# A message-passing layer on one core: hot rows over 64 rows in pairs, adjacency transposes one slot sooner

## The chip, the core and the metric

The kernel runs on one core of one Trainium2 chip. The metric is the device time of one execution in microseconds. Before the change it is 662.72 us, the median of 3 runs (662.59 to 663.58). The core has TensorE (PE, with its weight loads as PEld), VectorE (DVE), ScalarE (ACT), GpSimd (POOL) and SyncE (SP, which only issues DMAs here). Each has its own queue of instructions and runs it in order; they meet through semaphores.

## The reference

There are 32 graphs of 256 nodes with 64 features, and an adjacency matrix of zeros and ones for each. The layer (PNA) computes a message for each pair of nodes, reduces the messages over the neighbours in four ways, scales them by the degree and mixes them:

```python
h_mod = x_i @ W_pre[:64] + x_j @ W_pre[64:] + b_pre      # for each pair (i, j)
mean = sum_j adj * h_mod / deg;  std = sqrt(relu(sum_j adj * h_mod**2 / deg - mean**2) + 1e-5)
mx = max over neighbours of h_mod;  mn = min over neighbours of h_mod
m = [mean, mx, mn, std]
out = [x, m, m * log(deg + 1) / 4.86, m * 4.86 / log(deg + 1)] @ W_post + b_post
result = layernorm(x + out)                               # over the 64 features
```

As x_i's part is the same for all neighbours of i, the maximum over j needs only q_j = x_j @ W_pre[64:]; the minimum is the maximum of -q_j, and both are held side by side as 128 channels.

## The kernel before

**The maximum over neighbours** is made with look-ups. The 256 nodes are cut into 52 groups of 5 nodes. For each group a table holds, for each of the 32 subsets of its nodes, the maximum of q over that subset, for 128 channels. For a node i, the group's neighbours of i are one of these subsets, so the maximum over all neighbours is the maximum of 52 table entries. The entry is picked by a matmul of the table with a one-hot column ("hot rows"). As each table value is split into two parts (`parts`: a rounded one and the rest), a group has 64 rows, and two groups fill the 128 rows of the array. So there are R = 26 rows of tables, 13 for each half of the nodes.

- `hot_rows` (PE, L346): a matmul of a constant `sign` matrix with the 0/1 `mask` of neighbours gives a number per subset that exceeds 0 only for the right subset; `hot_copy` (ACT, L485) turns it into 0 or 1 with Relu and a bias. Each of the 26 rows r is one bf16 matmul of all 128 mask rows with 256 columns; only 10 of the nodes matter to it. A fill is two rows. It goes to one of the two tiles ps_hot0 and ps_hot1 in turn, and PE waits for the copy two fills back.
- `table_step` (DVE, L602) builds the table in 6 steps from ps_b, where `q_rows` (PE, L332) put q; `table_parts` (POOL, L773) splits it, once for each half of the groups, by a cast (L778) and a subtraction (L780). `table_transposes` (PE, L353) bring four rows at a time into ps_a, in 7 slots; `tableT_copy` (ACT, L492) takes them out. PE waits for the copy before, as ps_a is one tile.
- `look_up` (PE, L379): 4 matmuls of 64 rows and 256 columns for each fill, two for each row r, into ps_main0 or ps_main1 in turn. The first of 13 is copied to `acc` by ACT (`start_acc`, L518); DVE takes the maximum of the others into `acc` (`take_round`, L615, 12 per graph). Look-up f waits for round f-2.
- `fold` (DVE, L624) reduces `acc` in two instructions (`folded`, then `best`).

**The rest**: `adj_transposes` (PE, L314) into ps_a and `adjT_copy` (ACT, L465), the mask from it (`neighbours`, POOL, L748); `x_transposes`, `pq_nodes` into ps_a and `pq_copy`; `neighbour_sums` (PE, L367) into ps_b and `uv_copy`; nine instructions of statistics on POOL, and `std_root` on ACT; `ms_transposes` into ps_b and `msT_copy` (ACT, L512); `z_nodes` (PE, L406), `z_copy`, `scaled_sum` (POOL), and the norm: `square_sums`, `norm_root` (ACT), `norm_inverse` (DVE), `normalise` (POOL), and the store.

**Order.** The work is a software pipeline over five stages, P, Q, M, Z, Y. In step s, graph s is in P (its transposes, q, table), s-1 in Q (sums, statistics, hot rows, table transposes), s-2 in M (look-ups and rounds), s-3 in Z (fold, output matmuls), s-4 in Y (norm, store). There are 36 steps. On PE, ACT and DVE a step is cut into 13 slots (`for f in range(FILLS)`), and each engine's `one_step` (L423, L558, L702) says by hand which items stand in which slot and in which order. Look-up f opens slot f on PE. The table transposes are in slots 4 and 6 to 11 (T_SLOTS), the table steps in slots 6 to 11. Before the change hot rows stand in every slot, adjacency transposes of graph s in slot 0, the fold in slots 0 and 1. POOL has a list of its own per step (L811). SP loads graph b (a wait for the adjacency transposes two graphs back, then one for the x transposes) and then stores graph b-6.

Semaphores count up over the whole run; `wait(eng, s, value)` (L213) is a wait for a count. DVE also sums the degrees of four chunks of graphs in steps 0 and 1; POOL does the other four in steps 2 to 5 with a tree of additions (`degree_tree`, L801).

## Time and profile before

| what | value |
|---|---|
| median of 3 runs | 662.72 us |
| the profiled execution's own time | 663.17 us |
| its span, first to last instruction | 661.4 us |
| mean granted TensorE clock | 0.942 of full speed |
| busy: PE, PEld | 589.8 us, 419.9 us |
| busy: DVE, ACT, POOL | 596.8 us, 520.1 us, 457.2 us |

Busy time is the time in which an engine had at least one instruction in work. The granted clock is a share of 2.4 GHz. Matmuls overlap, so the distance between the starts of two items says more of their price than the length of one.

### The profile page before, as it was taken

To read this page: it belongs to the slowest core of one execution; us is meant where nothing else is said; L and a number is where in the kernel's file an instruction comes from. 1 tells how busy PE (TensorE), PEld (TensorE's weight loads), DVE (VectorE), ACT (ScalarE), POOL (GpSimd) and SP (SyncE) were. 2 spreads that over 40 slices of the span, in tenths; PEclk is the share of its full clock that TensorE was granted. 3 is DMA by queue.
4 is the path that set the end of the run, shared out by engine and by line. 5 is a ranking of instruction groups with operands and counts; after the bars stand their busy time and mean duration, and the time that the engine had idled before them with its cause. 6 is when DMAs were issued, how large, how long until landed. Compare 5 with 4: busy or idle time off the path is not lost.

```text
span 661.4 us, 13468 instructions
## 1 busy us (share of the span) xinstructions
PE 589.8 (89%) x4419; PEld 419.9 (63%) x4419; DVE 596.8 (90%) x713; ACT 520.1 (79%) x1130; POOL 457.2 (69%) x625
## 2 busy tenths in 40 slices
PE   4789899988999999999999999999999999999874
PEld 2456676666676666666666666666666666667653
DVE  2797989989999999999999999999999999999984
ACT  3657878888888888888888888888888888888831
POOL 3954898975687677666787676667876776668711
PEclk9665999979999999999999999999999999999975
DMA  7540202000000000000000000000010000000000
GB/s 231 180 149 17 68 21 88 26 21 9 21 24 26 25 25 25 22 14 15 26 25 25 25 26 25 21 6 25 25 26 26 25 25 21 9 2 5 5 5 12
DMA packets 20119, 23.12 MB, mean 35 GB/s; under 512 B 3412, under 2 KB 11732, under 8 KB 20052
## 3 DMA queue, kind: packets, MB, share of 16 engines
q1 hardware_dynamic: 20052, 22.26, 11.2%
q8 instruction: 38, 0.62, 0.4%
q14 instruction: 29, 0.24, 0.1%
HBM read 20.15 MB, written 2.10 MB: 34 GB/s over the span
## 4 chain that ended last, share of the span: by engine, by line
PE 56%; DVE 31%; issue 6%; ACT 1%; POOL 0%; DVEq 0%; POOLq 0%
DVE acc L622 29%; PE ps_main L393 18%; PE ps_hot L349 10%; PE ps_a L362 5%; PE ps_b L374 4%; PE ps_b L418 3%; PE ps_b L414 3%; PE ps_b L415 3%; PE ps_a L343 2%; PE ps_b L336 2%; PE ps_a L320 2%; PE ps_b L403 2%; DVE table L612 1%; PE ps_a L329 1%; DVE deg L645 1%
## 5 line engine op out<-in xcount | busy, mean ns | idle before, releaser
L622 DVE TENSOR_TENSOR acc<-ps_main,acc 128x1024 f32<-128x1024 f32 x384 | 468.4, 1220 | 38.0 <-PE ps_main L393 24.5
L489 ACT ACTIVATE hot<-ps_hot,hot_bias 128x512 fp32r<-128x512 f32 x416 | 282.0, 687 | 12.1 <-PE ps_hot L349 12.0
L393 PE MATMUL ps_main<-hot,tableT 64*128 64x256 f32 x1664 | 216.7, 341 | 25.2 <-DVE acc L622 24.0
L393 PEld LDWEIGHTS ps_main<-hot,tableT 64*128 64x128 f32 x1664 | 129.3, 192 | 112.9 <-issue 60.6
L495 ACT ACTIVATE tableT<-ps_a 128x512 fp32r<-128x512 f32 (+1 forms) x224 | 127.0, 567 | 65.2 <-PE ps_a L362 58.3
L349 PE MATMUL ps_hot<-mask,sign 128*128 128x256 bf16 x832 | 170.2, 288 | 1.0 <-ACT sign L552 0.7
L780 POOL TENSOR_TENSOR parts<-table,parts 128x832 fp32r<-128x832 f32 x64 | 134.9, 2107 | 5.2
L362 PE MATMUL ps_a<-ident_r,parts 128*128 128x128 f32 x832 | 112.5, 258 | 26.7 <-ACT tableT L495 13.2
L362 PEld LDWEIGHTS ps_a<-ident_r,parts 128*128 128x128 f32 x832 | 85.2, 143 | 72.3 <-issue 66.9
L798 POOL TENSOR_TENSOR result<-y_out,rstd 128x128 f32<-128x128 f32 x32 | 12.8, 401 | 125.7 <-DVE rstd L639 125.7
L612 DVE TENSOR_TENSOR table<-table,ps_b 128x52 f32<-128x52 f32 (+2 forms) x192 | 82.8, 432 | 16.0 <-PE ps_b L336 15.8
L778 POOL CAST parts<-table 128x832 fp32r<-128x832 f32 x64 | 61.8, 965 | 10.9 <-DVE table L612 10.9
L349 PEld LDWEIGHTS ps_hot<-mask,sign 128*128 128x128 bf16 x832 | 52.5, 101 | 24.2 <-issue 1.8
L752 POOL TENSOR_SCALAR mask<-adjT 128x512 bf16<-128x512 f32 x32 | 47.8, 1494 | 2.0 <-ACT adjT L469 2.0
L503 ACT ACTIVATE uv<-ps_b,deg_inv 128x128 f32<-128x128 f32 x64 | 20.0, 364 | 22.7 <-PE ps_b L374 19.4
L374 PE MATMUL ps_b<-pq,adjT 128*128 128x128 f32 x256 | 37.0, 291 | 0.1
L521 ACT ACTIVATE acc<-ps_main 128x1024 f32<-128x1024 f32 x32 | 32.8, 1026 | 4.3 <-PE ps_main L393 4.1
L374 PEld LDWEIGHTS ps_b<-pq,adjT 128*128 128x128 f32 x256 | 34.2, 208 | 1.4 <-issue 0.9
L418 PE MATMUL ps_b<-w_mx,best 128*128 128x192 f32 x128 | 32.8, 339 | 1.5 <-DVE best L634 1.5
L526 ACT ACTIVATE z<-ps_b 128x384 f32<-128x384 f32 x32 | 15.7, 491 | 22.1 <-PE ps_b L418 21.0
L414 PE MATMUL ps_b<-w_x,xT 65*128 65x192 f32 x128 | 33.0, 339 | 0.0
L415 PE MATMUL ps_b<-w_ms,msT 128*128 128x192 f32 x128 | 32.7, 338 | 0.0
(86 smaller groups left out, 635.7 us busy)
## 6 DMA issues: line engine op xcount, KB each, us to landing
adj_in<-in_adj_dram SPq DMA_DIRECT2D x32, 256.0 KB, 2.6
adj_all<-in_adj_dram SPq DMA_DIRECT2D x8, 1024.0 KB, 6.0
x_in<-in_x_dram SPq DMA_DIRECT2D x32, 64.0 KB, 1.8
out_dram<-result SPq DMA_DIRECT2D x32, 64.0 KB, 1.5
sign_f<-in_sign_dram SPq DMA_DIRECT2D x1, 832.0 KB, 4.4
w_ms<-in_L_gnn_W_post_dram SPq DMA_DIRECT2D x2, 48.0 KB
w_mx<-in_L_gnn_W_post_dram SPq DMA_DIRECT2D x2, 48.0 KB
w_fold<-in_L_gnn_W_post_dram SPq DMA_DIRECT2D x2, 48.0 KB
```

The source lines that it names most:

```text
L349: last = pe.matmul(ps_hot[(c + f) % 2][:, r % 2, :], sign[:, r % RH, :], mask[c % 2][:, r // RH, :], start=True, stop=True)
L362: last = pe.transpose(ps_a[:, (r % 4) * P:(r % 4 + 1) * P].bitcast(F32R), parts[c % 2][:, TILES * r:TILES * r + TILES].rearrange("p g a s ...
L374: last = pe.matmul(ps_b[:, t * P:(t + 1) * P], adjT[c % 2][:, k, t * P:(t + 1) * P], pq[c % 2][:, k, 1:3, :].rearrange("p a d -> p (a d)") ...
L393: last = pe.matmul(ps_main[(c + f) % 2][:, j, r % 2, :], tableT[c % 2][rows, r, :], hot[c % 2][rows, r, :], start=True, stop=True)
L414: pe.matmul(zt, xT[c % 4][:, t, 0:P], w_x[:].rearrange("d j o -> d (j o)"), start=True, stop=False)
L418: last = pe.matmul(zt, best[c % 2][:, t * P:(t + 1) * P], w_mx[:].rearrange("d j o -> d (j o)"), start=False, stop=True)
L489: nc.scalar.activation(hot[c % 2][:, 2 * f:2 * f + 2, :], ps_hot[(c + f) % 2][:], ACT.Relu, bias=hot_bias[:, 0:1]).then_inc(s_hot, 1)
L495: nc.scalar.activation(tableT[c % 2][:, 4 * f:4 * f + n, :], ps_a[:, 0:n * P].rearrange("p (r m) -> p r m", m=P), ACT.Copy).then_inc(s_tab ...
L612: nc.vector.tensor_tensor(table[c % 2][:, g, 1 << i:2 << i], table[c % 2][:, g, 0:1 << i], node, ALU.max) \
L622: nc.vector.tensor_tensor(a, ps_main[(c + r) % 2][:], a, ALU.max).then_inc(s_acc, 1)
L778: nc.gpsimd.tensor_copy(parts[c % 2][:, g, 0, :], table[c % 2][:, g, :]).then_inc(s_upper, 1)
L780: nc.gpsimd.tensor_tensor(parts[c % 2][:, g, 1, :], table[c % 2][:, g, :], parts[c % 2][:, g, 0, :], ALU.subtract).then_inc(s_lower, 1)
```

## The change

Hot rows. The 13 rows of a half no longer each use all 128 mask rows. Nodes 0 to 59 of a half lie in mask rows 0 to 63 and nodes 70 to 127 in rows 64 to 127; the six table rows of each kind need only 64 mask rows, and one row in each half (nodes 60 to 69) still needs all. A fill is now four matmuls of 64 rows, in pairs of a lower and an upper one, each of the pair to its own bank, or, in one mixed fill, two matmuls of 128 rows. So there are 7 fills (HOTS), and ps_hot is one tile of two banks, filled whole (the mixed fill: half). PE waits for the copy of the fill before. The 7 fills stand in slots 5 to 11, ahead of the table transposes; on ACT the hot copy stands ahead of the table copy. The order of rows in `hot` is that of the fills (PLACE), and a look-up finds its rows there.

Other items are moved: the adjacency transposes of graph s+1 to slot 12 of step s (the first ones ahead of all steps); both folds to slot 0 on DVE; square sums and the norm's root from slots 8 and 9 to slot 3 on ACT, the root of the variance from slot 11 to 12, and norm_inverse from slot 11 to 5 on DVE. On POOL the second half of table_parts waits for the fold of the same step, and `normalise` stands ahead of the scaled sum.

```diff
+Q = P // 2
+PURE = Q // K // TILES
+MIXED = PURE // 2
+HOTS = PURE + 1
+HOT_SLOTS = (5, 6, 7, 8, 9, 10, 11)
+def hot_fill(n):
+    if n == MIXED:
+        return [(t, 0, RH * t + PURE, PURE, slice(0, P), t) for t in range(H)]
+    t, i = divmod(2 * (n - (n > MIXED)), PURE)
+    return [(a, k, RH * t + (PURE + 1) * a + i + k, (PURE + 1) * a + i + k, slice(Q * a, Q * a + Q), t)
+            for k in range(2) for a in range(2)]
+def hot_places():
+    place, made = {}, {}
+    for n in range(HOTS):
+        for _, _, r, _, _, _ in sorted(hot_fill(n)):
+            place[r], made[r] = len(place), n
+    return place, made
+PLACE, MADE = hot_places()
...
-        ps_hot = [ctx.enter_context(nc.psum_tensor(f"ps_hot{i}", [P, 2, N], F32)) for i in range(2)]
+        ps_hot = ctx.enter_context(nc.psum_tensor("ps_hot", [P, 2, 2, N], F32))
...
-            def hot_rows(b, c, f):
-                wait(pe, s_hot, FILLS * b + f - 1)
-                for r in range(2 * f, 2 * f + 2):
-                    last = pe.matmul(ps_hot[(c + f) % 2][:, r % 2, :], sign[:, r % RH, :], mask[c % 2][:, r // RH, :],
+            def hot_rows(b, c, n):
+                wait(pe, s_hot, HOTS * b + n)
+                for bank, k, _, i, rows, t in hot_fill(n):
+                    last = pe.matmul(ps_hot[:, bank, k, :], sign[rows, i, :], mask[c % 2][rows, t, :],
                                      start=True, stop=True)
...
-                wait(pe, s_hot, FILLS * b + f + 1)
+                pe.wait_ge(s_hot, HOTS * b + max(MADE[r] for r in range(2 * f + 2)) + 1)
...
-                                         hot[c % 2][rows, r, :], start=True, stop=True)
+                                         hot[c % 2][rows, PLACE[r], :], start=True, stop=True)
...
+                    if "Q" in has and f == HOT_SLOTS[0]:
+                        wait(pe, s_mask, s)
+                    if "Q" in has and f in HOT_SLOTS:
+                        hot_rows(q, c - 1, HOT_SLOTS.index(f))
...
-                    if "Q" in has and f == 0:
-                        wait(pe, s_mask, s)
-                    if "Q" in has:
-                        hot_rows(q, c - 1, f)
...
-                    if "P" in has and f == 0:
-                        adj_transposes(p, c)
+                    if f == FILLS - 1 and s + 1 < B:
+                        adj_transposes(s + 1, c + 1)
...
+            adj_transposes(0, 0)
             steps(pe, one_step)
...
-            def hot_copy(b, c, f):
-                wait(act, s_hot_ps, FILLS * b + f + 1)
-                if f == 0:
+            def hot_copy(b, c, n):
+                wait(act, s_hot_ps, HOTS * b + n + 1)
+                if n == 0:
                     wait(act, s_round, FILLS * (b - 1))
-                nc.scalar.activation(hot[c % 2][:, 2 * f:2 * f + 2, :], ps_hot[(c + f) % 2][:], ACT.Relu,
+                places = sorted(PLACE[r] for _, _, r, _, _, _ in hot_fill(n))
+                to = hot[c % 2][:, places[0]:places[-1] + 1, :].rearrange("p (a k) n -> p a k n", a=2)
+                nc.scalar.activation(to, ps_hot[:, :, 0:len(places) // 2, :], ACT.Relu,
...
+                    if "Q" in has and f in HOT_SLOTS:
+                        hot_copy(q, c - 1, HOT_SLOTS.index(f))
                     if "Q" in has and f in T_SLOTS:
                         tableT_copy(q, c - 1, T_SLOTS.index(f))
-                    if "Q" in has:
-                        hot_copy(q, c - 1, f)
...
-                    if "Y" in has and f == 8:
+                    if "Y" in has and f == 3:
                         square_sums(o, c - 4)
-                    if "Q" in has and f == 11:
+                    if "Q" in has and f == FILLS - 1:
                         std_root(q, c - 1)
-                    if "Y" in has and f == 9:
+                    if "Y" in has and f == 3:
                         norm_root(o, c - 4)
...
-                    if "Z" in has and r in (0, 1):
-                        fold(n, c - 3, r)
-                    if "Y" in has and r == FILLS - 2:
+                    if "Z" in has and r == 0:
+                        fold(n, c - 3, 0)
+                        fold(n, c - 3, 1)
+                    if "Y" in has and r == 5:
                         norm_inverse(o, c - 4)
...
-                wait(pool, s_hot_ps, FILLS * (b - 1))
+                wait(pool, s_hot_ps, HOTS * (b - 1))
...
                 if "Q" in has:
+                    wait(pool, s_fold, 2 * min(s - 2, B))
                     table_parts(s - 1, c - 1, 1)
...
                 if "P" in has and not at(s, 1):
                     neighbours(s, c)
+                if "Y" in has:
+                    normalise(s - 4, c - 4)
                 if "Z" in has:
...
-                if "Y" in has:
-                    normalise(s - 4, c - 4)
                 if "P" in has:
                     table_parts(s, c, 0)
```

## Rows read from the trace of the kernel before

**Rows 1.** Windows view: from:to, length, busy us (and count) per engine, PE clock, DMA.
```profile
142.38:164.01 21.63, 19.45 (x140) 14.12 (x139) 18.34 (x23) 17.32 (x37) 13.49 (x19) 0.89 0.06 20
...
296.03:314.80 18.77, 17.40 (x138) 12.49 (x138) 17.90 (x22) 15.89 (x36) 13.52 (x19) 1.00 0.08 22
```

**Rows 2.** Chain of waits that ended last, from 296 to 335 us, by line.
```profile
by line: DVE acc L622 34.2%; PE ps_main L393 18.6%; PE ps_hot L349 10.5%; PE ps_b L374 6.3%; issue 5.9%; PE ps_a L362 4.8%; PE ps_b L414 3.4%; PE ps_b L415 3.4%; PE ps_b L418 3.3%; PE ps_a L343 2.3%; PE ps_b L336 2.2%; PE ps_a L320 1.5%; DV
```

**Rows 3.** Timeline of DVE: start, length, engine, line, operation; first and last full step.
```profile
61.36 1.32 DVE L630 TENSOR_TENSOR folded<-acc 128x512 f32<-128x512 f32 x1
...
615.15 0.70 DVE L630 TENSOR_TENSOR folded<-acc 128x512 f32<-128x512 f32 x1
```

**Rows 4.** Timeline of PE, slots 5 and 6 of one step.
```profile
302.52 0.50 PE L393 MATMUL ps_main<-hot,tableT 64*128 64x256 f32 x4
302.96 0.39 PE L349 MATMUL ps_hot<-mask,sign 128*128 128x256 bf16 x2
303.19 0.61 PE L343 MATMUL ps_a<-w_pq,xT 65*128 65x128 f32 x4
303.73 0.51 PE L393 MATMUL ps_main<-hot,tableT 64*128 64x256 f32 x4
304.07 0.59 PE L336 MATMUL ps_b<-xT,w_qq 64*128 64x260 f32 x2
304.62 0.53 PE L362 MATMUL ps_a<-ident_r,parts 128*128 128x128 f32 x4
```

**Rows 5.** Timeline of PE, slots 0 to 4 of the next step, and the start of slot 5.
```profile
313.13 0.51 PE L393 MATMUL ps_main<-hot,tableT 64*128 64x256 f32 x4 [0.48 <-DVE acc L622]
...
314.13 0.64 PE L320 MATMUL ps_a<-ident,adj_in 128*128 128x128 f32 x4
314.82 0.51 PE L393 MATMUL ps_main<-hot,tableT 64*128 64x256 f32 x4
...
315.49 1.06 PE L374 MATMUL ps_b<-pq,adjT 128*128 128x128 f32 x8
316.47 0.50 PE L393 MATMUL ps_main<-hot,tableT 64*128 64x256 f32 x4
...
317.45 0.50 PE L393 MATMUL ps_main<-hot,tableT 64*128 64x256 f32 x4
...
319.19 0.51 PE L393 MATMUL ps_main<-hot,tableT 64*128 64x256 f32 x4
...
321.30 0.50 PE L393 MATMUL ps_main<-hot,tableT 64*128 64x256 f32 x4
```

**Rows 6.** Groups by form: shapes and count, busy us, mean ns, idle before and releaser.
```profile
L489 ACT ACTIVATE hot<-ps_hot,hot_bias 128x512 fp32r<-128x512 f32 x416 | 282.0, 687 | 12.1 <-PE ps_hot L349 12.0
...
L521 ACT ACTIVATE acc<-ps_main 128x1024 f32<-128x1024 f32 x32 | 32.8, 1026 | 4.3 <-PE ps_main L393 4.1
...
L495 ACT ACTIVATE tableT<-ps_a 128x256 fp32r<-128x256 f32 x32 | 12.3, 385 | 0.6 <-PE ps_a L362 0.4
```

**Rows 7.** Timeline, copies on ACT and what waited on them on PE.
```profile
19.29 1.27 ACT L489 ACTIVATE hot<-ps_hot,hot_bias 128x512 fp32r<-128x512 f32 x2
...
20.03 0.11 PEld L349 LDWEIGHTS ps_hot<-mask,sign 128*128 128x128 bf16 x2 [0.53 <-ACT hot L489]
...
309.29 0.59 ACT L495 ACTIVATE tableT<-ps_a 128x512 fp32r<-128x512 f32 x1
...
310.03 0.51 PE L362 MATMUL ps_a<-ident_r,parts 128*128 128x128 f32 x4 [0.35 <-ACT tableT L495]
...
313.68 1.03 ACT L521 ACTIVATE acc<-ps_main 128x1024 f32<-128x1024 f32 x1 [0.15 <-PE ps_main L393]
...
314.60 0.38 ACT L515 ACTIVATE msT<-ps_b 128x256 f32<-128x256 f32 x1
```

**Rows 8.** Line of the look-ups from 306.58 to 306.65 us: durations, starts.
```profile
L393 PE MATMUL ps_main<-hot,tableT x2: 382/383/384, 306.6 to 306.6; 64*128 64x256 f32 x2
```

**Rows 9.** Line of the second fold: durations ns, least, median, most.
```profile
L634 DVE TENSOR_TENSOR best<-folded x32: 416/1045/1327, 65.1 to 652.0; 128x256 f32<-128x256 f32 x32
```

More of the change, by code:

```diff
@@ L51 @@
 FILLS = R // 2
+Q = P // 2
+PURE = Q // K // TILES
+MIXED = PURE // 2
+HOTS = PURE + 1
+assert K * TILES * (PURE + 1) >= Q and RH == 2 * PURE + 1
 TFILLS = -(-R // 4)
```

## The prediction, made before the change was run

> **What bounds the kernel now.** I read four views, in this order. The windows view of one step [rows 1] gives the picture: of 18.77 us, DVE is busy 17.90 and PE 17.40, ACT 15.89. The chain of waits over two steps [rows 2] says who holds the end: DVE's rounds have 34.2%, and PE's items nearly all the rest. So the step is a loop that changes engine: PE is the limit through slots 0 to 6, DVE's rounds from slot 7 to 11. The two folds that close steps 2 and 31 start 553.8 us apart [rows 3]: 29 steps, 18.77 each and 9.4 us more, lost in the early ones. What I forecast is thus one step, times about 30.
>
> The timeline of PE [rows 4, 5] gives the price of each item, from its start to the next one's. Look-up (LU) to hot rows 0.44; hot rows (HR) to the next item 0.23; four table transposes (TT) last 0.53, about 0.45 to a following LU; q_rows 0.55; pq_nodes 0.54; adjacency transposes (AT) 0.69; neighbour sums (NS) to the next LU 0.98. Slots 2, 3 and 4 last 0.98, 1.74 and 2.11, each with one HR of 0.23 in it.
>
> On ACT, a copy of 128x512 out of ps_hot takes 687 ns, and a plain one of 128x1024 out of ps_main takes 1026 [rows 6]. Two hot copies back to back take 1.27, so the second starts 0.59 behind the first, and the PE weight load that waited for the first (19.29 + 0.68 = 19.97) starts at 20.03, 0.06 later [rows 7]. A table copy that ends at 309.88 lets the waiting transposes go at 310.03, and I say 0.12 to their weight load [rows 7].
>
> **What goes.** Six of 13 HR groups: the matmuls stay 26 per step, but 24 of them use 64 rows and go in pairs. No row shows a bf16 pair; the nearest is the look-up, whose four 64-row matmuls take 0.44 with fp32 weights, where two full-height bf16 ones take 0.23 [rows 4]. In the first 0.06 us of a look-up two matmuls have already begun [rows 8], so the pairs do run together there. I take 0.23 for the four, with ends of 0.23 and 0.46 (no pairing). Slots 0 to 4 lose their HR entirely, 5 x 0.23 = 1.15 us, and slot 0 also its AT, 0.69 moved to slot 12. Slot 12 loses its HR.
> ACT: 13 copies at a pitch of 0.59 become six of 1024 and one of 512. A plain copy of 512 takes 0.59 (309.29) [rows 7], so the second half of a plain copy of 1024 costs 0.43; added to 687 it gives 1.12 us each; with the same overlap of 0.10, pitch 1.02. 7.7 us become 6.7.
> DVE: best takes 1045 ns in the middle and 416 at least [rows 9]. POOL's subtraction of table parts (L780) runs beside the long ones. POOL's new wait for the fold removes that, 0.63 us; fold then best without a round between costs about 0.15 twice in dependence, bounds 0 and 0.3 each. rstd moved to slot 5 and the earlier norm on POOL are worth under 0.1. So DVE needs 17.90 - 0.63 + 0.3, 17.6 us a step: a floor only.
> Nothing on SP: the loads wait for transposes that now come sooner, and each has over a step in hand. POOL is busy 13.52 of 18.77 [rows 1]; its new wait queues statistics, mask, normalise and table parts behind it, all due half a step later. Only steps 2 to 5, where a degree tree is added, may be late: 0 to 2 us in all, taken as 1.
>
> **What is added: a serial loop through one PSUM tile.** ps_hot was two tiles in turn; now each fill takes both banks, and HR(n) waits for hot copy n-1. In one fill after another this is HR 0.39, the release to ACT 0.04 (a look-up's end at 313.13 + 0.51, its copy at 313.68 [rows 5, 7]), the copy 1.12, the release 0.06: **1.62 us per fill**. The mixed fill, 512 wide, needs 1.19. PE has nothing like that much in slots 5 to 11 (1.21 in slot 5). Behind a waiting HR stand q_rows, TT and the next LU, and behind that LU, DVE. Fills 0 to 6 take at least 5 x 1.62 + 1.19 = 9.3 us. TT(n) also waits for table copy n-1, which ACT now issues behind hot copy n-1; walking both waits slot by slot, HR follows HR after 1.62, 1.68 (PE itself, with q_rows and TT), 1.62, 1.43 (the mixed fill, where TT's wait decides), 1.62 and 1.62: **9.6**.
> Then AT, now in slot 12, waits for the last table copy, because both use ps_a, and ACT does it behind the last hot copy. HR(6) to copy 0.43; copy pitch 1.02; table copy of 256 columns 0.385 [rows 6]; release 0.12; AT 0.69: the next step's LU(0) comes **2.65 us behind HR(6)**. Before, AT stood in slot 0 and its wait was long met.
> Last, NS in slot 1 waits for the msT copy, which stands on ACT behind the accumulator's start. From LU(0) at 313.13 that start comes at 313.68 and msT's at 314.60 and ends at 314.98 [rows 5, 7]: 1.85, and 0.10 of release. The old NS came 2.36 behind LU(0), with HR, AT, LU and HR in that time; with three of these gone the copy shows, at 1.95.
>
> One step, from LU(0) to LU(0): to NS 1.95; NS 0.98; slot 2, 0.98 - 0.23 = 0.75; slot 3, 1.51; slot 4, 1.88; LU(5) 0.44; fills 0 to 6, 9.6; tail 2.65. **Sum 19.76 us, against 18.77 now and DVE's floor of 17.6.** Split at LU(5): LU(0) to LU(5) was 8.17 (313.13 to 321.30) and becomes 7.07, 1.10 saved of the 1.84 taken out, since msT's copy takes the rest; LU(5) to LU(0) was 10.61 (302.52 to 313.13, its end set by DVE) and becomes 12.69, 2.08 lost. What is late next is then not DVE but ACT's copies, and rounds wait for look-ups.
>
> A rule of the Trainium skill has the two sides of this: TensorEngine Tiling, section PSUM Bottleneck, says that tiling speeds up TensorE but not the evacuation of PSUM, so that the copy may become the limit. Here rows already show it for the table's loop (TT waits for its copy in [rows 7]). The same page's Theoretical Speedup, up to 2x for 64 rows, would give only the 1.4 us off PE, and a step at DVE's floor.
>
> **The total.** 29 steps by (19.76 - 18.77) = 28.7; the first look-up step, begun behind degree sums on DVE, +0.5 (bounds -1 and +2); the degree trees +1; step 32, with no next batch to transpose, 0; the end 0. Together +30 on the profiled execution's own 663.17 (span 661.4, 1.8 around it): 693. The median of the runs shown lies 0.45 lower: **693 us**, rounded.
>
> **Rivals.**
> 1. The loop of copies is hidden and DVE binds. It would need the hot copy to fit in a slot of PE: fill pitch 1.29 rather than 1.62, or the AT wait to be met early. For it: DVE has most of the chain [rows 2]; 1.84 us leave PE exactly where it is the limit. Against: 1.12 us of copy is in series with HR by the code's own wait. Price: a step between 17.6 and 18.3, middle 18.0, that is -0.77 x 30 = **640 us**, faster. It decides once fills come every 1.3 us.
> 2. The bounds meet: PE waits as I say, but half the tail of 2.65 or of the 9.6 is shorter, so the step stays 18.6 to 18.9: **663 us**.
> 3. The pairs do not run side by side. Each fill's HR is 0.23 longer, 6 x 0.23 = 1.4 a step on the serial loop: **735 us**. For it: 0.44 for four look-up matmuls is no less than four times half of HR's 0.23. Against: two of them start together [rows 8].
> 4. TensorE's clock falls more often. PE is now busy 17.4 of 18.77 at full clock; it would wait over 3 us a step. One old step, between the folds at 142.38 and 164.01, had a mean granted clock of 0.89 and took 21.6 [rows 1], 2.9 more. In a quarter of the steps that is +22: **715 us**.
> The change may also not do what it says if places in hot are not one block; they are, so I give this nothing.
>
> **Chances.** Forecast 0.58 (686 to 700); rival 1, 0.16; rival 2, 0.10; rival 3, 0.05; rival 4, 0.11. A measurement of this kernel can tell 0.2% from nothing. Faster by over 0.2%: 0.16 and a third of rival 2, 0.20. Within: 0.04. Slower: 0.76. The range leaves out rival 3, the upper half of rival 4 and most of rival 1: 655 to 712. The likeliest case alone: 684 to 702.
>
> **What would show it.** In a step's timeline: hot copies of about 1.12 us; in slots 6, 8, 10 and 11 an HR that starts 0.06 behind the end of the copy before it; AT behind the last table copy and LU(0) 2.6 us behind the last HR; NS released by msT; rounds on DVE with some 2 us of idle time per step. The windows view should have DVE at 17.2 to 17.7 of 19.8. If hot copies have idle ACT before them and PE waits for rounds instead, rival 1 holds and my serial loop was wrong. If best still takes 1 us, POOL's wait does nothing. If the HR group lasts over 0.5, it is rival 3; a granted clock under 0.95 in the middle steps is rival 4.

## The result, and the profile after

The changed kernel takes **775.2 us** (median of 4 runs, 773.9 to 779.42) where the kernel before, run beside it, takes 663.15: a ratio of 1.170, 95% interval 1.165 to 1.175. I had forecast 693 us, with a range of 655 to 712. Slower was right; the size was not: 112 us lost instead of 30.

The page first: busy time by engine, the granted clock in 40 slices, and the chain that ended last, by engine.

```profile
PE 683.9 (88%) x4419; PEld 472.8 (61%) x4419; DVE 590.7 (76%) x713; ACT 508.9 (66%) x938; POOL 443.7 (57%) x625
...
PEclk9999999965555999999995555699999999999655
...
PE 50%; ACT 25%; issue 7%; DVE 2%; POOL 0%; ACTq 0%; POOLq 0%; DVEq 0%
```

PE has six groups of hot rows fewer per step, and yet is busy 683.9 us where it was 589.8. The clock row says why: three stretches, one of them at the end, with 5 tenths of the full clock (a fourth, at the start, does not show in it; see below). Over the whole span DVE has gone from 31% of the chain to 2%, and ACT from 1% to 25%. The kernel before:

```profile
PE 56%; DVE 31%; issue 6%; ACT 1%; POOL 0%; DVEq 0%; POOLq 0%
```

In one step of the changed kernel at full clock (306.5 to 326.2, by line), to be set beside [rows 2], no line of DVE is among those shown:

```profile
by line: ACT hot L519 31.1%; PE ps_main L420 13.3%; ACT tableT L525 11.8%; issue 9.5%; PE ps_b L401 5.7%; PE ps_a L389 4.9%; PE ps_hot L376 4.7%; PE ps_b L441 4.7%; PE ps_a L347 3.6%; PE ps_b L442 3.3%; PE ps_b L445 3.3%; ACT msT L545 2.0%;
```

So the limit did move from DVE's rounds to the copies, as forecast.

Windows view of four steps, from fold to fold (from:to, length, busy us and count of PE, PEld, DVE, ACT, POOL, granted clock, DMA share, GB/s), to be set beside [rows 1]:

```profile
60.53:88.79 28.26, 27.68 (x139) 19.28 (x138) 18.36 (x23) 16.45 (x26) 18.51 (x25) 1.00 0.15 50
186.70:214.96 28.26, 27.68 (x139) 19.28 (x138) 17.99 (x22) 15.69 (x29) 13.09 (x18) 0.50 0.05 15
285.24:306.45 21.21, 18.58 (x139) 12.88 (x140) 17.65 (x21) 15.59 (x29) 13.02 (x19) 0.92 0.07 20
306.45:326.19 19.74, 17.11 (x139) 11.79 (x140) 17.65 (x22) 15.59 (x29) 13.06 (x19) 1.00 0.07 21
```

The last row is the step that I had forecast: 19.74 us against 19.76. The second is the same step at 1.2 GHz, the lower of the two levels: 28.26, with PE busy 27.68 of it. The third is one that falls at its start and recovers: 21.21. The first has the same length and the same busy PE as the second, though its recorded clock is 1.00: there the record is wrong and the durations are right.

Between the folds at 60.53 and 719.54 lie 29 steps, 659.01 us where it was 553.79 [rows 3]. The lengths fall in four kinds: 8 of about 28, in groups; 3 of 22.3, in which such a group ends; 8 of 21.21; and 10 of 19.7 to 19.8, which mostly alternate with those. The sum: 29 steps at full clock are 572.5; what lies above that is 86.5 (67.2 in the first kind, 7.6 in the second, 11.8 in the third), where the kernel before had 9.4. So of 105.2 us more in these steps, 28.1 are the longer step and 77.1 (86.5 less the 9.4) are the clock. Behind the last full step another 7.7 are lost: from the fold at 719.54 to the last one at 763.31 are 43.8 us, with a granted clock of 0.52 and 0.50 in the two steps, where the same stretch took 36.1. The head is 0.8 shorter. That is 112, all of it.

The full-clock step itself. Timeline of PE across the seam between two steps and into slot 5 (start, length, engine, line, operation, count, and in brackets the idle time before it with its releaser), to be set beside [rows 5]:

```profile
305.29 0.71 PE L347 MATMUL ps_a<-ident,adj_in 128*128 128x128 f32 x4 [0.62 <-ACT tableT L525]
305.94 0.50 PE L420 MATMUL ps_main<-hot,tableT 64*128 64x256 f32 x4
...
307.92 1.13 PE L401 MATMUL ps_b<-pq,adjT 128*128 128x128 f32 x8 [0.69 <-ACT msT L545]
...
313.31 0.50 PE L420 MATMUL ps_main<-hot,tableT 64*128 64x256 f32 x4
313.66 0.39 PE L376 MATMUL ps_hot<-mask,sign 64*128 64x256 bf16 x4
...
318.48 0.39 PE L376 MATMUL ps_hot<-mask,sign 128*128 128x256 bf16 x2
...
319.84 0.39 PE L376 MATMUL ps_hot<-mask,sign 64*128 64x256 bf16 x4
...
321.45 0.39 PE L376 MATMUL ps_hot<-mask,sign 64*128 64x256 bf16 x4 [0.17 <-ACT hot L519]
...
323.06 0.39 PE L376 MATMUL ps_hot<-mask,sign 64*128 64x256 bf16 x4
...
325.02 0.71 PE L347 MATMUL ps_a<-ident,adj_in 128*128 128x128 f32 x4 [0.62 <-ACT tableT L525]
325.67 0.50 PE L420 MATMUL ps_main<-hot,tableT 64*128 64x256 f32 x4
```

The four 64-row matmuls of a fill last 0.39, as two full ones did, so the pairs do run side by side. Hot rows start 1.61 apart, 1.36 at the mixed fill; the adjacency transposes wait 0.62 for the last table copy; the neighbour sums wait 0.69 for msT. These are the two waits of PE at the seam, and they come within 3 us of each other. Before, the seam had one, 0.48, for a round [rows 5].

ACT in the same step, the copy and the two behind it:

```profile
314.10 1.12 ACT L519 ACTIVATE hot<-ps_hot,hot_bias 128x1024 fp32r<-128x1024 f32 x1 [0.18 <-PE ps_hot L376]
...
323.49 1.12 ACT L519 ACTIVATE hot<-ps_hot,hot_bias 128x1024 fp32r<-128x1024 f32 x1
324.50 0.38 ACT L525 ACTIVATE tableT<-ps_a 128x256 fp32r<-128x256 f32 x1
```

And, on PE, the start of the step of 21.21, behind the same two waits, then the start of a long fall:

```profile
286.71 1.88 PE L401 MATMUL ps_b<-pq,adjT 128*128 128x128 f32 x8 [0.69 <-ACT msT L545]
288.52 0.79 PE L420 MATMUL ps_main<-hot,tableT 64*128 64x256 f32 x4
...
160.87 2.04 PE L401 MATMUL ps_b<-pq,adjT 128*128 128x128 f32 x8 [1.07 <-ACT msT L545]
```

The neighbour sums take 1.88 and 2.04 instead of 1.13, a look-up 0.79 instead of 0.50. In both the look-ups ahead of the second wait still last 0.50, and the neighbour sums behind it are slow; in the first it is back at 2.4 GHz by 290.9, in the second it comes back only in the step that begins at 243.21, the third behind it.

### The profile page after: what moved, and what is told of

Same layout as the page of the kernel before. It is cut to its first block, busy times and chain, and to the rows that moved or that the text cites. A ratio compares the mean times of both kernels' runs of the same rounds, so it can differ in the third digit from the quotient of the medians.

```text
span 773.4 us, 13277 instructions
## 1 busy us (share of the span) xinstructions
PE 683.9 (88%) x4419; PEld 472.8 (61%) x4419; DVE 590.7 (76%) x713; ACT 508.9 (66%) x938; POOL 443.7 (57%) x625
## 4 chain that ended last, share of the span: by engine, by line
PE 50%; ACT 25%; issue 7%; DVE 2%; POOL 0%; ACTq 0%; POOLq 0%; DVEq 0%
ACT hot L519 17%; PE ps_main L420 15%; ACT tableT L525 6%; PE ps_a L389 6%; PE ps_b L401 6%; PE ps_hot L376 5%; PE ps_b L441 4%; PE ps_b L445 3%; PE ps_b L442 3%; PE ps_a L347 3%; DVE acc L652 2%; PE ps_a L356 2%; ACT msT L545 1%; PE ps_a L370 1%; PE ps_b L363 1%
## 5 line engine op out<-in xcount | busy, mean ns | idle before, releaser
L519 ACT ACTIVATE hot<-ps_hot,hot_bias 128x1024 fp32r<-128x1024 f32 (+1 forms) x224 | 236.4, 1055 | 40.5 <-PE ps_hot L376 37.5
L420 PE MATMUL ps_main<-hot,tableT 64*128 64x256 f32 x1664 | 255.2, 394 | 7.1 <-DVE acc L652 7.1
L420 PEld LDWEIGHTS ps_main<-hot,tableT 64*128 64x128 f32 x1664 | 157.0, 234 | 77.7 <-issue 36.8
L389 PE MATMUL ps_a<-ident_r,parts 128*128 128x128 f32 x832 | 126.5, 282 | 17.9 <-ACT tableT L525 15.5
L376 PE MATMUL ps_hot<-mask,sign 64*128 64x256 bf16 (+1 forms) x832 | 106.6, 325 | 12.2 <-ACT hot L519 5.4
L401 PE MATMUL ps_b<-pq,adjT 128*128 128x128 f32 x256 | 55.1, 384 | 15.7 <-ACT msT L545 13.4
L401 PEld LDWEIGHTS ps_b<-pq,adjT 128*128 128x128 f32 x256 | 47.6, 279 | 22.4 <-issue 22.2
L376 PEld LDWEIGHTS ps_hot<-mask,sign 64*128 64x128 bf16 (+1 forms) x832 | 28.9, 108 | 42.6 <-ACT hot L519 32.8
L347 PE MATMUL ps_a<-ident,adj_in 128*128 128x128 f32 x128 | 28.0, 354 | 25.6 <-ACT tableT L525 17.4
L441 PE MATMUL ps_b<-w_x,xT 65*128 65x192 f32 x128 | 45.8, 447 | 0.0
```

Source lines behind the costliest of these rows:

```text
L376: last = pe.matmul(ps_hot[:, bank, k, :], sign[rows, i, :], mask[c % 2][rows, t, :], start=True, stop=True)
L389: last = pe.transpose(ps_a[:, (r % 4) * P:(r % 4 + 1) * P].bitcast(F32R), parts[c % 2][:, TILES * r:TILES * r + TILES].rearrange("p g a s ...
L401: last = pe.matmul(ps_b[:, t * P:(t + 1) * P], adjT[c % 2][:, k, t * P:(t + 1) * P], pq[c % 2][:, k, 1:3, :].rearrange("p a d -> p (a d)") ...
L420: last = pe.matmul(ps_main[(c + f) % 2][:, j, r % 2, :], tableT[c % 2][rows, r, :], hot[c % 2][rows, PLACE[r], :], start=True, stop=True)
L441: pe.matmul(zt, xT[c % 4][:, t, 0:P], w_x[:].rearrange("d j o -> d (j o)"), start=True, stop=False)
L519: nc.scalar.activation(to, ps_hot[:, :, 0:len(places) // 2, :], ACT.Relu, bias=hot_bias[:, 0:1]).then_inc(s_hot, 1)
```

## Experiments

Each is one program run beside the kernel before on the same chip, whose medians lie between 662.25 and 662.92; a ratio is to those, with its 95% interval. "Theories" in the quoted expectations are those of that moment.

### Fill the waits of the seam

If the clock falls because PE waits at the seam, matmuls that compute nothing new, put into the waits, should bring back the forecast step. Three kernels repeat look-ups (the same products into the same place):

```diff
+REPEATS = {1: 1, 12: 2}     # b_repeat;  k_repeat1: {1: 1};  l_repeat12: {12: 2}
-                for r in range(2 * f, 2 * f + 2):
+                for r in [r for _ in range(1 + REPEATS.get(f, 0)) for r in range(2 * f, 2 * f + 2)]:
```

> The changed kernel with look-up 12 issued three times and look-up 1 twice (same values written again), which fills the two waits at the seam with matmuls and so adds next to nothing to a full-clock step (19.8 us). Theory 1 (the waits let the clock fall): no 28 us steps, total 690 to 700. Theory 2 (kind of work, not the waits): total stays near 775. The serial loop of hot copies remains in both.

> The changed kernel with only look-up 1 issued twice: this fills the wait of the neighbour sums (0.69 us) but not that of the adjacency transposes (0.62). If both waits together make the clock fall, one of them filled is enough: 690 to 700. If the transposes' wait alone does it, 740 to 780. If total waiting time per step counts, something between, 700 to 740.

> The changed kernel with only look-up 12 issued three times: this fills the wait of the adjacency transposes (0.6 to 0.8 us) but not the neighbour sums' (0.69). Adds twice the array work of k_repeat1, which gave 719 with short falls in every second or third step. If the amount of added work counts: 695 to 710. If the place counts, 719 to 775.

b_repeat takes 690.15 us, ratio 1.042 [1.038, 1.047]. l_repeat12 (look-up 12 three times) takes 690.61, 1.041 [1.039, 1.044]; one of its four runs took 701.0. k_repeat1 (look-up 1 twice) takes 718.87, 1.089 [1.082, 1.096]; in its profile 16 of 29 steps are longer than 20 us. What the repeats do to the waits, at the seam of l_repeat12 and, in the last line, of b_repeat:

```profile
438.60 0.98 PE L421 MATMUL ps_main<-hot,tableT 64*128 64x256 f32 x12
439.73 0.71 PE L348 MATMUL ps_a<-ident,adj_in 128*128 128x128 f32 x4
...
442.36 1.13 PE L402 MATMUL ps_b<-pq,adjT 128*128 128x128 f32 x8 [0.69 <-ACT msT L546]
```

```profile
406.96 1.13 PE L402 MATMUL ps_b<-pq,adjT 128*128 128x128 f32 x8 [0.45 <-ACT msT L546]
```

So l_repeat12 fills the wait ahead of the adjacency transposes and leaves the other at 0.69. The one repeat of look-up 1 (b_repeat, k_repeat1) fills the wait ahead of the neighbour sums only in part: 0.45 of 0.69 are left. A step of b_repeat in the windows view, and a long stretch of it:

```profile
405.49:425.20 19.71, 17.80 (x151) 12.51 (x152) 17.66 (x21) 15.58 (x29) 13.04 (x19) 1.00 0.08 22
...
200.00:600.00 400.00, 360.77 (x3044) 253.09 (x3042) 358.84 (x429) 317.21 (x589) 262.02 (x364) 1.00 0.07 21
```

12 matmuls more in the step, and it is 0.03 shorter, not longer; over 400 us the clock does not fall (ahead of them one step, from 122.24, took 26.42). So work **added** to PE takes off 85 us. This is what shows that the 82 us between forecast and result are the clock: with it up, the changed kernel takes 690, and 693 had been forecast. Eight matmuls ahead of the adjacency transposes do all of it; four ahead of the neighbour sums, two thirds (56 us). Whether the place or the amount makes that difference isn't shown, as l_repeat12 adds twice the matmuls of k_repeat1; its 690.61 lies below both ranges of its expectation, nearer to that for the amount.

### The adjacency transposes, moved alone and moved back

```diff
 a_at0 (the changed kernel):
+                    if "P" in has and f == 0:
+                        adj_transposes(p, c)
-                    if f == FILLS - 1 and s + 1 < B:
-                        adj_transposes(s + 1, c + 1)
 x_at0_repeat: a_at0 and REPEATS = {12: 1};   r_at12: the kernel before, with the lines the other way round
```

> The changed kernel with the adjacency transposes put back in slot 0 (AT wait for the last table copy gone). Theory 1 (waits at the seam between two steps, AT's 0.62 and the neighbour sums' 0.69 us, let TensorE's clock fall): both waits shrink, the clock stays up, a full-clock step is 18.6 us, total 655 to 670. Theory 2 (the clock falls because 64-row hot rows count as little work, wherever the waits are): full-clock step 18.6 but falls remain, granted clock under 0.9, total over 700.

> The changed kernel with the adjacency transposes back in slot 0 (a_at0: full-clock step 18.88, falls of the clock in most runs, 679 to 852) and look-up 12 issued twice. The repeat fits into the wait before look-up 0, so the full-clock step stays 18.9. If the amount of array work per time decides the clock, most falls go: 662 to 680 in all runs. If not, the spread of a_at0 stays.

> The kernel before with only the adjacency transposes moved to slot 12. There the hot rows do not stand ahead of the last table copy, so they wait for nothing, and PE had 0.77 us of idle time in that slot; look-up 1 waits for round 12 either way. Same step, 18.77 us, total 660 to 664. If a seam wait appears as in the changed kernel, 675 or more.

Back in slot 0, the step at full clock is 18.88 instead of 19.74, 0.1 from the kernel before, with the same serial loop of fills.

```profile
300.01:318.89 18.88, 17.11 (x138) 11.76 (x138) 17.64 (x21) 15.53 (x30) 13.04 (x19) 1.00 0.07 22
```

But its runs scatter, 679.01, 690.15, 701.47 and 851.52, with a mean recorded clock from 0.932 down to 0.612, so no ratio is given. Neither expectation is met: the falls are not gone, though both waits of the seam are. Here is a seam behind which the clock falls:

```profile
336.17 0.50 PE L420 MATMUL ps_main<-hot,tableT 64*128 64x256 f32 x4 [0.17 <-DVE acc L651]
336.81 0.66 PE L430 MATMUL ps_b<-ident,ms 128*128 128x128 f32 x2
...
338.98 1.77 PE L401 MATMUL ps_b<-pq,adjT 128*128 128x128 f32 x8
```

PE has waited 0.17 for a round, and the neighbour sums no longer wait; the transposes and sums are slow all the same. So the two waits of 0.62 and 0.69 are not needed for a fall. With one repeat of look-up 12 it is 667.55, 1.007 [1.005, 1.009], with one run of four at 679.3: four matmuls more in the step remove most of the falls here too. Moved alone in the kernel before, where ps_hot has two tiles and the last table copy is long done, the transposes cost nothing: 661.38, 0.999 [0.997, 1.002]. So the "one slot sooner" is dear only together with the late copies: 0.86 us per step, 25 in 29, of the 28 that the step lost. The rest, serial fills included, costs 0.1 a step: slots 0 to 4 gain what slots 5 to 12 lose.

### Is it the 64-row pairs, or the waits?

c_full makes each matmul of a fill 128 rows high again, four in a fill; o_after_twice issues each pair twice. Both keep the copies and what waits for what.

```diff
 c_full:
-    return [(a, k, RH * t + (PURE + 1) * a + i + k, (PURE + 1) * a + i + k, slice(Q * a, Q * a + Q), t)
+    return [(a, k, RH * t + (PURE + 1) * a + i + k, (PURE + 1) * a + i + k, slice(0, P), t)
 o_after_twice:
-                for bank, k, _, i, rows, t in hot_fill(n):
+                for bank, k, _, i, rows, t in hot_fill(n) * (2 if n != MIXED else 1):
```

> The changed kernel with all hot-row matmuls over 128 rows again, the 7 fills, the single ps_hot tile and the slots kept. HR of a fill grows from 0.23 to 0.46 us, and the serial loop by 0.23 a fill: a full-clock step 21.1 us. Theory 1 (waits): the waits at the seam are as before, so the clock falls as often, total 800 or more. Theory 2 (64-row work): the clock stays up, total 730 to 740.

> The changed kernel as it is, every 64-row pair issued twice (the same values again), in slots 5 to 11. The waits at the seam stay 0.62 and 0.69 us; HR of a fill is about 0.2 longer in the serial loop, full-clock step 21.1 us. If the waits at the seam alone make the clock fall, it falls as before, total over 800. If missing array work anywhere does, fewer falls: 720 to 760.

c_full takes 780.99 us, 1.162 [1.153, 1.170], o_after_twice 768.58, 1.157 [1.152, 1.161]. Neither expectation is met whole. The step at full clock is 21.44 and 21.02, so 1.70 and 1.28 longer, where six fills of 0.23 more had been put at 1.4. Over 29 steps that is 49 and 37 us on the 690 of the kernel with its clock up; what is left for the clock is some 40 us in each (an estimate from these medians), half of the changed kernel's. Falls at the seam remain, but there is no long stretch of low steps. A step of o_after_twice in the windows view (26.17 us, mean clock 0.74), and its start on PE, behind an adjacency wait that is 0.84 here and not 0.62:

```profile
335.83:362.00 26.17, 24.09 (x164) 17.20 (x163) 17.75 (x22) 15.56 (x29) 13.08 (x19) 0.74 0.06 16
```

```profile
335.31 0.71 PE L347 MATMUL ps_a<-ident,adj_in 128*128 128x128 f32 x4 [0.84 <-ACT tableT L525]
...
338.09 2.05 PE L401 MATMUL ps_b<-pq,adjT 128*128 128x128 f32 x8
```

Next the pairs without the rest of the change: e_pairs13 is the kernel before with 13 fills, each one pair (one two-bank tile, PE waits for the copy of the fill before; 12 fills of 64 rows, one of 128). f_pairs_moves adds the moves of the section below. n_full13 has the same copies and waits with 128-row matmuls; m_twice issues the pairs twice.

```diff
+def hot_fill(n):
+    if n == PURE:
+        return [(t, RH * t + PURE, PURE, slice(0, P), t) for t in range(H)]
+    t, i = divmod(n - (n > PURE), PURE)
+    return [(a, RH * t + (PURE + 1) * a + i, (PURE + 1) * a + i, slice(Q * a, Q * a + Q), t) for a in range(2)]
...
-                wait(pe, s_hot, FILLS * b + f - 1)
+                wait(pe, s_hot, FILLS * b + f)
+                for bank, _, i, rows, t in hot_fill(f):
+                    last = pe.matmul(ps_hot[:, bank, 0, :], sign[rows, i, :], mask[c % 2][rows, t, :],
 n_full13: slice(0, P) for the pair's rows;   m_twice: hot_fill(f) * (2 if f != PURE else 1)
```

> The kernel before with its hot rows over 64 rows, but one pair per slot in all 13 slots, each copied out (128x512) before the next; nothing else moved. A fill is two matmuls that run together, 0.12 us instead of 0.23, and its wait, 0.28 + 0.04 + 0.69 + 0.06 = 1.07 us, is shorter than a slot. Theory 1 (the change lost by the grouping of seven large fills and the waits at the seam, not by 64-row matmuls): slots 0 to 6 shrink by 7 x 0.11, a step 18.0 us, total 638 to 645, clock as before. Theory 2 (64-row work itself makes the clock fall): longer than 663 with a granted clock under 0.9.

> The same one pair per slot, and the change's moves off PE: fold in one piece, POOL waiting for it, norm in slots 3 and 5 and ahead on POOL. DVE's floor falls to 17.65 us a step. Theory 1: step 17.7 to 17.9, total 632 to 640. If POOL's table parts still meet the fold, or waits lower the clock, 645 or more.

> One pair per slot as in e_pairs13, with every 64-row pair issued twice (the same values again), so that TensorE streams as many hot columns as before the change. Theory 2 (pairs leave TensorE with too little array work per step for the clock to come back, however busy the trace shows it): the clock returns, total 660 to 690. Theory 3 (the wait for each copy of a pair, in series, keeps the clock down): total stays over 900. Theory 4 (64-row bf16 matmuls as a kind): over 900 too.

> e_pairs13 with its two matmuls per slot over 128 rows again, the serial wait for each copy kept. A fill costs PE 0.23 and its wait is 1.18 us, near a slot, so some 0.1 to 0.2 us is lost per late slot where rounds hide it: full-clock step 18.8 to 19.2. Theory 2 (too little array work in pairs): clock as before the change, 662 to 680. Theory 3 (serial wait): over 900. Theory 4 (64-row kind): 662 to 680.

e_pairs13 takes 967.46 us, 1.461 [1.458, 1.464]; f_pairs_moves 966.31, 1.459 [1.456, 1.462]; m_twice 785.87, 1.185 [1.181, 1.189]; n_full13 744.76, 1.121 [1.115, 1.127]. The last two lie between the ranges of their expectations. A typical step of e in the windows view and two rows of its PE, then a step of m and one of n:

```profile
474.52:503.71 29.19, 27.65 (x141) 19.31 (x140) 17.60 (x21) 16.58 (x36) 13.48 (x19) 1.00 0.05 14
```

```profile
506.36 0.40 PE L365 MATMUL ps_hot<-mask,sign 64*128 64x256 bf16 x2 [0.54 <-ACT hot L505]
506.69 2.07 PE L390 MATMUL ps_b<-pq,adjT 128*128 128x128 f32 x8
```

```profile
515.15:537.16 22.01, 18.34 (x163) 12.50 (x163) 17.68 (x22) 16.38 (x36) 13.45 (x19) 1.00 0.06 19
```

```profile
485.24:506.34 21.10, 18.32 (x140) 12.50 (x139) 18.05 (x21) 16.22 (x36) 13.45 (x19) 1.00 0.06 20
```

e_pairs13 and n_full13 differ in nothing but the height of the matmuls, 64 or 128 rows, and lie 223 us apart. The first is at 1.2 GHz for 927 of its 966 us: its steps are 29.2 (a few early ones up to 30.7), and the neighbour sums last 2.07. It comes back only in the step that has no next graph's transposes and products any more, for some 10 us, as a look-up shows:

```profile
925.12 0.79 PE L409 MATMUL ps_main<-hot,tableT 64*128 64x256 f32 x4
...
927.64 0.51 PE L409 MATMUL ps_main<-hot,tableT 64*128 64x256 f32 x4
```

 Its recorded clock was 0.986, 0.535, 0.674 and 1.0 in four runs that took the same time to 0.5%, so only durations can be believed. And PE is busy 27.65 of 29.19 us there, and the clock does not rise; n_full13 falls in some of its early steps, but from 210.73 on, busy 18.32 of 21.10, it stays up to its last full step. Issuing the pairs twice (m) brings it back too, with some falls and 22.01 a step. So what is in the matmuls counts, beside the waits between them: with the same waits, half-height hot rows kept the clock low, and full height, or twice as many, did not. n_full13's own step was missed: 19.2 was expected at most, and the serial wait shows twice at the seam:

```profile
507.86 0.39 PE L365 MATMUL ps_hot<-mask,sign 128*128 128x256 bf16 x2 [0.85 <-ACT hot L505]
...
510.50 0.39 PE L365 MATMUL ps_hot<-mask,sign 128*128 128x256 bf16 x2 [0.86 <-ACT hot L505]
```

Two tiles of pairs in turn, which would take the serial wait away, need four banks for ps_hot, where the kernel gives it two (ps_main has four, ps_a and ps_b one each). That wasn't tried.

### The moves off PE

d_fold is the kernel before with the fold in one piece and POOL's wait for it; j_moves has these, norm_inverse in slot 5, square sums and the norm's root in slot 3, and `normalise` ahead of the scaled sum.

```diff
 d_fold:
-                    if "Z" in has and r in (0, 1):
-                        fold(n, c - 3, r)
+                    if "Z" in has and r == 0:
+                        fold(n, c - 3, 0)
+                        fold(n, c - 3, 1)
+                    wait(pool, s_fold, 2 * min(s - 2, B))
                     table_parts(s - 1, c - 1, 1)
 j_moves, also:
-                    if "Y" in has and r == FILLS - 2:
+                    if "Y" in has and r == 5:
                         norm_inverse(o, c - 4)
```

> The kernel before with only the fold in one piece and POOL's wait for it. best falls from 1.05 to 0.42 us. As the step before is set by PE in slots 0 to 6 and by rounds 7 to 11, of which the fold is no part, theory 1 says no change, 661 to 665. If DVE as a whole is the limit, 0.4 us x 30 steps less: 650.

> The kernel before with only the change's moves off PE (fold in one piece, POOL's wait, square sums and norm root in slot 3, norm inverse in slot 5, normalise ahead of the scaled sum). Without the early norm the fold in one piece met POOL's first table parts and best took 1.99 us. Theory 1: with the early norm those parts run before the fold, best takes 0.42, and as the loop through PE's slots 0 to 6 does not hold the fold, the step stays near 18.7, total 656 to 664. If best stays near 2 us, 695 as before.

d_fold takes 698.71 us, 1.055 [1.051, 1.059]: a clear miss. j_moves takes 662.57, 1.000 [0.997, 1.002] (10 runs; one of them, 1109.74, is not explained). The line of the second fold in d_fold (least, median, most ns), and the timeline of POOL and DVE in one step:

```profile
L634 DVE TENSOR_TENSOR best<-folded x32: 424/1986/1996, 61.9 to 686.0; 128x256 f32<-128x256 f32 x32
```

```profile
342.58 0.40 POOL L799 TENSOR_TENSOR result<-y_out,rstd 128x128 f32<-128x128 f32 x1 [5.33 <-DVE rstd L639]
342.93 0.88 POOL L779 CAST parts<-table 128x832 fp32r<-128x832 f32 x1
...
343.89 2.27 POOL L781 TENSOR_TENSOR parts<-table,parts 128x832 fp32r<-128x832 f32 x1
...
344.46 1.99 DVE L634 TENSOR_TENSOR best<-folded 128x256 f32<-128x256 f32 x1
```

`normalise` is last but one in POOL's list and waits 5.33 us for rstd, which DVE makes in slot 11. Behind it stand the **first** half's parts, whose subtraction is then on its way when best starts: best ends 0.3 behind it, after 1.99 us instead of 0.42. The wait that was added holds back the second half's only. With rstd in slot 5, the first half's parts start as soon as the table is there, and in j_moves their subtraction ends 0.6 ahead of best (291.35 and 292.00). The changed kernel has both:

```profile
L664 DVE TENSOR_TENSOR best<-folded x32: 424/425/427, 61.3 to 764.1; 128x256 f32<-128x256 f32 x32
```

So the early norm, which I had priced under 0.1 us, is what pays for the fold in one piece: without it 36 us are lost. With it, DVE is busy 17.51 instead of 17.90 us in j_moves' step, and the step is 18.71 instead of 18.77: DVE was not alone in setting it.

### Towards a kernel that beats both

PE is the limit in slots 0 to 5, DVE in 6 to 12. s_spread (on j_moves) keeps 128-row fills of two tiles, but none in slots 3 to 5: two each in slots 9, 10 and 11. u_tab12 (on j_moves) moves the table transposes from slots 4 and 6 to 11 to slots 6 to 12.

```diff
 s_spread:
+AHEAD = {9: 6, 10: 8, 11: 10}
+BEHIND = {0: 0, 1: 1, 2: 2, 6: 3, 7: 4, 8: 5, 9: 7, 10: 9, 11: 11, 12: 12}
 u_tab12:
-T_SLOTS = (4, 6, 7, 8, 9, 10, 11)
+T_SLOTS = (6, 7, 8, 9, 10, 11, 12)
-                wait(pe, s_tabT, TFILLS * (b - 1) + 1)
+                wait(pe, s_tabT, TFILLS * (b - 1))
```

> The kernel before with the moves off PE (as j_moves) and the 128-row fills 3 to 12 shifted: none in slots 3, 4 and 5, two in slots 9, 10 and 11. All array work stays. The loop through slots 1 to 6 loses 3 x 0.23 = 0.69 us, and in slots 9 to 11 PE and ACT have some 0.3 us each before they pass DVE's 1.63. Theory: step 18.0 us, total 636 to 645, clock as before. If ACT's copies in slots 9 to 11 bind, 650 to 662.

> The kernel before with the moves off PE (j_moves, step 18.70) and the table transposes in slots 6 to 12 instead of 4 and 6 to 11. The loop through slots 1 to 6 loses the 0.37 us of slot 4, and slot 12, where PE waited 0.77 us for DVE, takes the two short ones. All array work stays. Theory: step 18.35 us, total 650 to 655, faster than before by over 1%. If the last table copy pushes the accumulator's start on ACT, and with it the seam, 660.

s_spread: 663.02, 1.002 [1.000, 1.004], a step of 18.79 where 18.0 was expected. Hot rows (HR) taken out from between a look-up and the output products save 0.13, not 0.23: slot 3 is 1.61 for 1.74, since the second product starts 0.43 behind the first, and 0.33 with HR ahead of them. Three more copies of ACT in slots 9 to 11 make the accumulator's start late (0.96 behind its look-up, 0.55 in j_moves), and msT with it. **u_tab12: 650.48 us, 0.981 [0.979, 0.983]**, 5 runs of 649.03 to 651.12: faster than both. A step of j_moves in the windows view and, on PE, the look-up that follows its slot 12 and opens the next step, then the same of u_tab12:

```profile
291.15:309.86 18.71, 17.38 (x139) 12.48 (x138) 17.51 (x21) 16.18 (x36) 13.03 (x19) 1.00 0.08 22
```

```profile
308.25 0.51 PE L393 MATMUL ps_main<-hot,tableT 64*128 64x256 f32 x4 [0.74 <-DVE acc L622]
```

```profile
544.95:563.28 18.33, 17.43 (x139) 12.49 (x138) 17.52 (x21) 16.15 (x37) 13.02 (x19) 1.00 0.09 23
```

```profile
561.67 0.51 PE L391 MATMUL ps_main<-hot,tableT 64*128 64x256 f32 x4 [0.20 <-DVE acc L620]
```

0.74 us of waiting for a round become 0.20: transposes that stood where PE is the limit now fill a wait that was there anyway. It is 0.4 a step, 12 us in all, and has nothing of the pairs.

## Why the prediction was right and wrong

**The step: right, 19.74 for 19.76.** Its terms, with HR for hot rows, NS for neighbour sums and LU for look-up, forecast and measured: HR to HR 1.62, 1.68, 1.62, 1.43, 1.62, 1.62 (9.6 together) against 1.61, 1.61, 1.60, 1.36, 1.61, 1.61 (9.4). Hot copy 1.12 and 1.12. HR(6) to look-up 0: 2.65 and 2.61. To NS 1.95 and 1.98; NS to the next look-up 0.98 and 1.06. Slots 2, 3 and 4: 0.75, 1.51, 1.88 and 0.78, 1.61, 1.94: here "minus 0.23" was wrong by up to the 0.10 that s_spread shows. LU(5) to HR 0.44 and 0.35. The misses cancel: that the sum is right to 0.02 is luck, that it is right to some 0.2 is not. The fold's term has the right size (best 0.42, DVE busy 17.65 for 17.6), but not for the reason given: "POOL's new wait for the fold removes that" fails in d_fold, which has this wait and takes 1.99 for best; it needs the early norm, put at under 0.1.

**That the wait of the adjacency transposes (AT) is the dear part** stood in the sum as a tail of 2.65, and a_at0 shows its net price, 0.86 a step. **Rival 1** (DVE binds) falls with DVE's 2% of the chain; **rival 2** with the step of 19.74, where it asked for 18.6 to 18.9; **rival 3** with HR groups of 0.39. What was said for rival 3 was misread: 0.44 is a little less than four times half of 0.23, which is 0.46.

**Rival 4 was the case, and its term was mis-sized.** This is the step of the prediction that failed: the forecast's own sum has nothing for more falls of the clock, and the rival that had them was nearly 4 times too small (22 us for the 77 and 7.7 measured). Its sign, a granted clock under 0.95 in the middle steps, is there, with 0.92 and 0.50. I had written: "in a quarter of the steps that is +22: 715 us", 2.9 us a fallen step, and a chance of 0.11. Measured: 8 steps of 29 were low for all or nearly all of their length, which is near that quarter, at up to 8.5 us each (28.26 for 19.74), 67 us together; 3 more lost 7.6 together, 8 lost 1.47 each at the seam, and the tail another 7.7. So 19 of 29 fell in some part. The 2.9 was taken from an old step with a mean clock of 0.89 [rows 1], one that was low for a fraction of its length. The bound from the other side was missing, a step low from end to end. I had also said what speaks for it ("it would wait over 3 us a step"; measured, PE is idle for 2.63 of 19.74) and then left it at 0.11. I had reasoned from how often the kernel before fell, while the change altered two things that the runs then showed to matter: it took work off PE where it now waits (l_repeat12: eight matmuls put into the first wait of the seam take off 85 us), and it halved the height of the hot rows' matmuls (e_pairs13 and n_full13: 223 us apart).

A page of the Trainium skill tells of such a case: TensorE: Matmul & The Clock Gate, section A second HAM failure mode: psum-queue depth-cycling, has a kernel in which frequent short idle times between groups of matmuls made the clock go up and down. The changed kernel agrees as far as its waits are short (0.62 and 0.69 us at the seam) and its clock goes up and down; that these two waits do it isn't shown, as a_at0 falls without them.

**What stays open.** The runs don't say what quantity the chip looks at. Added matmuls and full height both help, but c_full, with the 26 full-height hot-row matmuls per graph of the kernel before, still falls in some steps, and so do m_twice and o_after_twice, which issue the 64-row pairs twice; all three also have longer steps than the kernel before. What of this counts, the idle time of PE, where it lies, or the work in the matmuls, was not separated. Why a fall ends within 5 us in one step and only in the fourth step in another was not found. That half-height pairs prolong a fall is shown by e against n and m; in the changed kernel itself it is only supported (o_after_twice has no stretch of several low steps, but its waits differ as well). And the falls vary from run to run: a_at0 has 679 to 852, j_moves one run of 1109.74, and the kernel before one of 706.64 in the 19 beside m_twice.

## What to carry to other kernels

Price a change that adds waits to TensorE, or takes rows out of its matmuls, at both levels of its clock: work out the step with every matmul at 1.2 GHz, and if that step is nearly half as long again (28.26 for 19.74 here), a fall can be the largest term of the sum, whatever the critical path says. Cheap test: put repeated matmuls into the waits; if the kernel gets faster, it was the clock. And a copy that empties a single PSUM tile stands in series with what fills it: count it against what PE has to do in that slot, and put moved PE items where the engine waits anyway (u_tab12, 1.9%), not where they wait for the last copy.

## What the runs showed of the chip that I had not expected

- TensorE can be busy 95% of the time and stay at 1.2 GHz: e_pairs13, 27.65 of 29.19 us a step, for 927 of 966 us. With 128-row matmuls in the same places it is at 2.4 GHz from 211 us on: 745 us.
- Added matmuls made a kernel 85 us faster (775 to 690).
- The recorded clock can be wrong by a factor of two: 1.00 in a step of 28.26 us whose twin has 0.50; 0.535 to 1.0 over runs of equal time. The length of a known matmul (a look-up of 0.50 or 0.79, neighbour sums of 1.06 to 1.16 or 2.04 to 2.08) tells the level.
- DVE's fold of 256 columns, 0.42 us alone, takes until POOL's subtraction of 832 columns beside it has ended: 1.05 in the kernel before, 1.99 in d_fold.
- Four bf16 matmuls of 64 rows, in pairs to two banks, last 0.39 us, as long as two of 128 rows.
